# First products of chunk 0 in PSUM places 3, 0, 1, 2 behind filler matmuls, and a new order of calls on five engines

## The chip, the cores and the metric

One Trainium2 chip; the kernel runs as one program on its 8 cores, each core with an eighth of the batch and no exchange between cores. The metric is the device time of the slowest core in microseconds (us); lower is better. Each core has TensorE (PE, matrix products into PSUM, which has 8 banks of 512 fp32 columns), VectorE (DVE), ScalarE (ACT), GpSimd (POOL, which works on SBUF alone here) and SyncE (SP, which issues most of the DMAs). Each engine works through its own instruction list in order and waits on semaphores that other engines raise.

## The reference

A two-layer graph attention network over 128 graphs of 64 nodes with 256 features, then a feed-forward block, two layer norms and a residual:

```python
def _gat_heads(x, adj, W, a):
    Wh = jnp.einsum('bnf,hfo->bhno', x, W)
    f1 = jnp.einsum('bhno,ho->bhn', Wh, a[:, :O])
    f2 = jnp.einsum('bhno,ho->bhn', Wh, a[:, O:])
    e = f1[:, :, :, None] + f2[:, :, None, :]
    e = jnp.where(e > 0, e, LEAKY_ALPHA * e)
    e = jnp.where(adj[None, None] > 0, e, NEG_INF)
    attn = jax.nn.softmax(e, axis=-1)
    return jnp.einsum('bhnm,bhmo->bhno', attn, Wh)

h = jax.nn.elu(_gat_heads(x, adj, W_heads, a_heads))      # 4 heads of 256
h = jnp.transpose(h, (0, 2, 1, 3)).reshape(B, N, -1)
out = jax.nn.elu(_gat_heads(h, adj, W_out[None], a_out[None])[:, 0])
y = jnp.maximum(out @ w1 + b1, 0.0) @ w2 + b2 + out
# layer norm of y with ln_gamma, ln_beta; then x = layernorm(x + that)
```

## The kernel before

A core has 16 graphs, laid out as 8 tiles of 128 rows (two graphs each) and 4 chunks (`CHUNKS`) of two tiles. Everything is fp32; large products are done as three fast products of a high part and a low part of each operand (`W_hi`, `W_lo` and so on): ScalarE copies to the high part (`w_high`, `x_high`, `h_high`, `wo_high`, all recorded at line 405), and GpSimd or VectorE subtracts it from the original for the low part (`w_low` line 295, `xt_low` line 832, `h_low` line 327).

Start. The attention vectors of three heads are brought to all rows by `a_spread` (line 1179: twelve matmuls, of `a_hi` and `a_lo`, into PSUM banks 0, 1 and 2). VectorE multiplies each with that head's weights and sums (`score_weights_v`, line 751). Chunk 0 goes another way than chunks 1 to 3: its products x W per head are computed directly by `first_product(h)` (lines 1249 to 1251, twelve matmuls each) in the PSUM bank `XW_BANKS[h]`, copied to SBUF by `xw_copy(h)`, and used by `first_attend(t, h)` (line 1264) with the transposed attention of tile `t`, which ScalarE's `pt_copy` (tile 0) and VectorE's `pt_copy` (tile 1, line 828) take out of PSUM. Before the change `first_product` of heads 0 to 2 goes to banks 0 to 2, which `a_spread` has filled, and so waits until VectorE has read them (`scorew_out`). `score_terms(c)` (line 1203) needs all score weights; its result for chunk 0 reaches SBUF in VectorE's `f_copy(0)` (line 769), with which the attention of the first tiles begins. TensorE has filler products of constants (`warm_early`, `warm_scores`, lines 1413 and 1419, results unused): five calls before `a_spread`, four after it, and one behind `first_product(2)`.

Middle. For chunks 1 to 3, `attend(c, t, ft)` gives Y, which `y_high` and `y_low` split; `head_high` and `head_low` (lines 1289 to 1297) give the heads; `h_exps`, `h_ramp`, `h_finish` apply the ELU; `h_high` and `h_low` split it; `project_high` and `project_low` (lines 1316 to 1322) multiply with the second layer's weights.

End. The second layer's tiles are taken in five runs (`RUNS`, tiles 0-1, 2-3, 4-5, 6, 7), each through attention, feed-forward and the two norms. Per run, `stats`, `join` and `root` or `inverse` give mean and 1/sqrt. For runs 0, 1 and 2 (`NORM_ON_ACT`) VectorE computes a shift (`shift_2`, line 987) and ScalarE normalizes (`norm_act`, line 545); for runs 3 and 4 VectorE does (`norm_2`, line 997), after ScalarE's `root_2` (line 563) and VectorE's `inverse_v2` (line 903). SyncE stores the five runs in the order 0 to 4, and each store first waits for its run:

```python
            for j in range(len(RUNS)):
                if j in NORM_ON_ACT:
                    sp.wait_ge(y_scaled, NORM_ON_ACT.index(j) + 1)
                else:
                    sp.wait_ge(y_ready, j + 1 - len(NORM_ON_ACT))
                sp.dma_start(out[:, run_tiles(j)], xr[:, run_tiles(j)]).then_inc(stored, 16)
```

The order of work on each engine is that of a list of calls written out by hand at the end of each engine's block (ScalarE from line 578, VectorE from 1001, TensorE from 1433, GpSimd from 356).

Of the kernel before, what the change touches and what calls it, by code (L numbers as in the profile page):

```python
# [13 lines left out]
P = 128  # L14
# [19 lines left out]
def build(nc, x_nodes, x_cols, x_rows, W_first, W, W_last_t, W_out, w12, a_rows, rows3, out_rows, out):  # L34
    CHUNKS, (N2, G, F) = x_cols.shape[0], x_nodes.shape[1:]
    HD, _, FT, O = W.shape[0] + 1, *W.shape[1:]
# [9 lines left out]
    with ExitStack() as ctx:  # L46
# [73 lines left out]
        XW_BANKS = (0, 1, 2, 0)  # L120
# [157 lines left out]
        def _(pool):  # L278
# [79 lines left out]
            w_low(1)  # L358
            w_low(2)
            w_low(3)  # L360
            wo_low(0)
            zeros()
            wo_low(1)
            spread_late_f2(3)
            x_low(1)
            h_low(0, 0)
            wo_low(2)
            h_low(0, 1)
            h_low(0, 2)
            less_max(3)  # L370
            wo_low(3)
            h_low(0, 3)
            spread_late_f2(4)
# [3 lines left out]
            h_low(1, 2)  # L377
            x_low(3)
            h_low(1, 3)
            h_low(2, 0)  # L380
            add_b2(0)
            h_low(2, 1)
            h_low(2, 2)
            add_beta()
            h_low(2, 3)
            inverse_1(0)
            h_low(3, 0)
            add_b2(1)
            h_low(3, 1)
# [4 lines left out]
            add_b2(2)  # L394
            inverse_2(1)
            add_b2(3)
# [4 lines left out]
        def _(act):  # L401
# [178 lines left out]
            w_high(1)  # L580
            w_high(2)
            w_high(3)
            xw_copy(0)
            score_weights_copy()
            xw_copy(1)
# [4 lines left out]
            exp_1(1)  # L590
            x_high(1)
            pt_copy()
            xw_copy(2)
            wo_high(1)
            xw_copy(3)
            exp_1(2)
            wo_high(2)
            x_high(2)
            h_exps(0, 0)
            h_exps(0, 1)  # L600
            h_ramp(0, 0)
            pt_high(2, 0)
            pt_high(2, 1)
            h_high(0, 0)
            h_exps(0, 2)
            h_ramp(0, 1)
            h_ramp(0, 2)
            h_exps(0, 3)
            h_high(0, 1)
            h_ramp(0, 3)  # L610
            h_high(0, 2)
            y_high(1, 0)
            y_high(1, 1)
            wo_high(3)
            h_high(0, 3)
# [3 lines left out]
            h_ramp(1, 0)  # L619
            w_copy(0, 0)  # L620
            w_copy(0, 1)
            pt_high(3, 0)
            pt_high(3, 1)
            h_exps(1, 1)
            h_high(1, 0)
            h_ramp(1, 1)
            h_exps(1, 2)
            h_high(1, 1)
            h_ramp(1, 2)
            h_exps(1, 3)  # L630
            scores_2(0)
            h_ramp(1, 3)
            h_high(1, 2)
            y_high(2, 0)
            h_high(1, 3)
            exp_2(0)
            y_high(2, 1)
            pt2_copy(0)
            o_exps(0)
            exp_1(4)  # L640
# [1025 lines left out]
```

## Time and profile before

| | |
|---|---|
| median of 3 runs | 109.26 us (109.2 to 110.78) |
| span in the profiled execution, slowest core | 108.1 us |
| spans of the 8 cores | 106.3 to 108.1 us |
| TensorE busy | 98.5 us (91%) |
| VectorE / ScalarE / GpSimd busy | 82.9 / 79.7 / 57.8 us |

The profile covers one execution on its slowest core, core 1. The median lies 1.2 us above its span (start and end of the program lie around the span). A busy TensorE is not one at its peak, since the ends of its matmuls are modelled: the distance between the starts of successive matmuls tells its pace. Matmuls of plain fp32 operands appear as two passes, so one filler product is two rows.

### The profile page before, as it was taken

To read this page: it belongs to the slowest core of one execution; us is meant where nothing else is said; L and a number is where in the kernel's file an instruction comes from. 1 tells how busy PE (TensorE), PEld (TensorE's weight loads), DVE (VectorE), ACT (ScalarE), POOL (GpSimd) and SP (SyncE) were. 2 spreads that over 40 slices of the span, in tenths; PEclk is the share of its full clock that TensorE was granted. 3 is DMA by queue.
4 is the path that set the end of the run, shared out by engine and by line. 5 is a ranking of instruction groups with operands and counts; after the bars stand their busy time and mean duration, and the time that the engine had idled before them with its cause. 6 is when DMAs were issued, how large, how long until landed. Compare 5 with 4: busy or idle time off the path is not lost. (4 is left out here: it accounts for less than half of the span.)

```text
span 108.1 us, 2085 instructions; the slowest of 8 cores (106.3 to 108.1 us)
## 1 busy us (share of the span) xinstructions
PE 98.5 (91%) x702; PEld 91.1 (84%) x702; DVE 82.9 (77%) x247; ACT 79.7 (74%) x168; POOL 57.8 (53%) x51
## 2 busy tenths in 40 slices
PE   4599999999999999999999999999999999899600
PEld 4599996999699999799999999999999998669300
DVE  3469347986899779799693599793997789987991
ACT  4244329799998989899359999878798766838860
POOL 4064406439789899659403559952078771056000
PEclk9999999999999999999999999999999999999995
DMA  2989999997000000000000000000000002000025
GB/s 33 263 165 331 262 314 318 329 356 297 24 0 6 3 0 0 0 6 0 0 0 0 0 0 6 0 0 0 0 9 3 0 0 100 0 0 0 6 108 183
DMA packets 3195, 8.44 MB, mean 78 GB/s; under 512 B 360, under 2 KB 624, under 8 KB 2928
## 3 DMA queue, kind: packets, MB, share of 16 engines
q1 hardware_dynamic: 3168, 8.29, 24.9%
q8 instruction: 6, 0.10, 0.4%
q14 instruction: 5, 0.04, 0.1%
q10 hardware_dynamic: 16, 0.01, 0.1%
HBM read 7.25 MB, written 1.05 MB: 77 GB/s over the span
## 5 line engine op out<-in xcount | busy, mean ns | idle before, releaser
L327 POOL TENSOR_TENSOR h_lo<-h_full,h_hi 128x512 fp32r<-128x512 f32 x16 | 21.1, 1324 | 18.9 <-ACT h_hi L405 17.5
L1316 PE MATMUL ps<-Wo_hi,h_hi 128*128 128x256 f32 x64 | 17.0, 292 | 0.2 <-ACT h_hi L405 0.2
L1317 PE MATMUL ps<-Wo_lo,h_hi 128*128 128x256 f32 x64 | 16.3, 282 | 0.0
L1289 PE MATMUL ps<-Y_hi,W_hi 128*128 128x256 f32 x48 | 12.7, 292 | 0.0
L1316 PEld LDWEIGHTS ps<-Wo_hi,h_hi 128*128 128x128 f32 x64 | 12.1, 188 | 0.4 <-issue 0.4
L847 DVE SCALAR_TENSOR_TENSOR h_full<-h_full,ps 128x512 f32<-128x512 f32 x16 | 10.8, 683 | 2.0 <-ACT h_full L485 1.7
L1290 PE MATMUL ps<-Y_hi,W_lo 128*128 128x256 f32 x48 | 12.2, 281 | 0.0
L1317 PEld LDWEIGHTS ps<-Wo_lo,h_hi 128*128 128x128 f32 x64 | 12.1, 189 | 0.1
L1322 PE MATMUL ps<-Wo_hi,h_lo 128*128 128x256 f32 x64 | 11.8, 289 | 0.0
L480 ACT ACTIVATE h_full<-ps 128x512 f32<-128x512 f32 x16 | 9.4, 595 | 3.1 <-PE ps L1297 3.0
L485 ACT ACTIVATE h_full<-h_full,ones 128x512 f32<-128x512 f32 x16 | 11.4, 721 | 0.2
L405 ACT ACTIVATE h_hi<-h_full 128x512 fp32r<-128x512 f32 x16 | 9.9, 624 | 0.4 <-DVE h_full L847 0.4
L300 POOL TENSOR_TENSOR Wo_lo<-place_Wo,Wo_hi 128x512 fp32r<-128x512 f32 x4 | 5.2, 1288 | 8.7 <-ACT Wo_hi L405 8.7
L1322 PEld LDWEIGHTS ps<-Wo_hi,h_lo 128*128 128x128 f32 x64 | 9.4, 189 | 0.1
L1289 PEld LDWEIGHTS ps<-Y_hi,W_hi 128*128 128x128 f32 x48 | 9.0, 188 | 0.1
L1290 PEld LDWEIGHTS ps<-Y_hi,W_lo 128*128 128x128 f32 x48 | 9.1, 189 | 0.1
L842 DVE TENSOR_TENSOR Y_lo<-ps,Y_hi 128x1024 fp32r<-128x1024 f32 x6 | 7.3, 1222 | 1.2 <-ACT Y_hi L405 1.2
L1405 PE MATMUL ps<-w_sb,place_W 128*128 128x256 f32 x32 | 8.0, 388 | 0.1
L1383 PE MATMUL ps<-place_xT,w_sb 128*128 128x256 f32 (+1 forms) x40 | 7.9, 340 | 0.0
L1297 PE MATMUL ps<-Y_lo,W_hi 128*128 128x256 f32 x48 | 7.8, 285 | 0.0
L307 POOL TENSOR_TENSOR x_lo<-place_x,x_hi 128x1024 fp32r<-128x1024 f32 x3 | 7.6, 2535 | 0.0
L295 POOL TENSOR_TENSOR W_lo<-place_W,W_hi 128x512 fp32r<-128x512 f32 x4 | 4.3, 1090 | 6.0 <-ACT W_hi L405 6.0
(141 smaller groups left out, 287.4 us busy)
## 6 DMA issues: line engine op xcount, KB each, us to landing
place_x<-in_x_nodes SPq DMA_DIRECT2D x3, 512.0 KB, 13.2
place_xT<-in_x_cols SPq DMA_DIRECT2D x4, 256.0 KB, 9.3
place_Wo<-in_W_out SPq DMA_DIRECT2D x1, 1024.0 KB, 10.1
xr<-in_x_rows SPq DMA_DIRECT2D x1, 1024.0 KB, 18.1
place_W<-in_W SPq DMA_DIRECT2D x3, 256.0 KB, 5.4
out<-xr SPq DMA_DIRECT2D x3, 256.0 KB, 2.0
w_sb<-in_w SPq DMA_DIRECT2D x1, 512.0 KB, 13.9
rows_sb<-in_rows SPq DMA_DIRECT2D x1, 384.0 KB, 14.3
```

Source lines behind the costliest of these rows:

```text
L327: g_.tensor_sub(h_lo[:, h], h_full[:, h], h_hi[:, h].bitcast(F32)).then_inc(h_lo_s, 1)
L405: return s_.activation(dst, src, ACT.Copy)
L480: s_.activation(h_full[:, h], ps[:, h], ACT.Exp).then_inc(h_exp, 1)
L485: s_.activation(h_full[:, h], h_full[:, h], ACT.Relu, bias=ones[:, 0:1], scale=-1.0).then_inc(h_min, 1)
L847: v_.scalar_tensor_tensor(h_full[:, h], h_full[:, h], -1.0, ps[:, h], ALU.mult, ALU.max).then_inc(h_elu, 1)
L1289: mm(place, W_hi[:, h, ft, o], Y_hi[:, ft, h], start=ft == 0 and ot == 0, stop=False)
L1290: mm(place, W_lo[:, h, ft, o], Y_hi[:, ft, h], start=False, stop=False)
L1316: mm(place, h_hi[:, h, n], Wo_hi[:, h * OT + i], start=h == 0 and i == 0, stop=False)
L1317: mm(place, h_hi[:, h, n], Wo_lo[:, h * OT + i], start=False, stop=False)
L1322: ins = mm(ps[:, 4 + t, 0:WC], h_lo[:, h, n], Wo_hi[:, h * OT + i], start=False, stop=h == HD - 1 and i == OT - 1)
L1383: ins = mm(h1_place(j, ft), w1_sb[:, ot, ft * P:(ft + 1) * P], oT[:, r, ot], start=ot == 0, stop=ot == OT - 1)
L1405: ins = mm(ps[:, FFN_BANKS[j], i * O:(i + 1) * O], h1[:, t, ft], w2_sb[:, ft], start=ft == 0 and not SUM_ON_PE[j], stop=ft == FT - 1)
```

## The change

It does four things.

1. `XW_BANKS` becomes `(3, 0, 1, 2)`. The first product of head 0 goes to bank 3, which nothing has used, and waits for no score weights; that of head h waits for `scorew_out` h. `first_attend(t, h)` then needs the copies up to h+1 (two for head 0, where it needed all four). `score_terms(2)` and `(3)`, which use bank 3, wait for the first copy.
2. `a_spread` issues its six `a_hi` products first, which need only `a_hi`, then waits for `a_lo` and issues the other six.
3. The filler: six calls before `a_spread` (five before), five behind it (four), none behind `first_product(2)` (one). `warm_scores` goes.
4. The lists of calls of ScalarE, VectorE, GpSimd and TensorE are in a new order almost throughout. No call other than filler is added or taken away, and SyncE's list is the same.

```diff
-        XW_BANKS = (0, 1, 2, 0)
+        XW_BANKS = (3, 0, 1, 2)
...
                 pe.wait_ge(s_const_v, 3)
+                pe.wait_ge(arow_hi, 1)
+                for h in range(HD - 1):
+                    for w in range(2):
+                        j = h * 2 + w
+                        mm(ps[:, h, w * O:(w + 1) * O], pick[:, j:j + 1].broadcast_to([P, P]), a_hi, start=w == 0, stop=False)
                 pe.wait_ge(arow_lo, 1)
...
+                if TERM_BANKS[c] == XW_BANKS[0]:
+                    pe.wait_ge(xw_out, 1)
...
-                if h < HD - 1:
-                    pe.wait_ge(scorew_out, h + 1)
-                else:
-                    pe.wait_ge(xw_out, 1)
+                if h:
+
+                    pe.wait_ge(scorew_out, h)
...
-                pe.wait_ge(xw_out, HD if h == 0 else h + 1)
+
+                pe.wait_ge(xw_out, min(h + 2, HD))
...
             first_product(2)
-            warm_scores(1)
             score_terms(2)
+            score_terms(3)
             att_transpose(0)
+            att_transpose(1)
             first_product(3)
-            att_transpose(1)
-            score_terms(3)
-            first_attend(0, 1)
             first_attend(0, 0)
             first_attend(1, 0)
+            first_attend(0, 1)
             first_attend(1, 1)
             first_attend(0, 2)
```

On VectorE `xt_low` now stands ahead of `score_weights_v(0)`, and `f_copy(2)` ahead of `pt_copy`. Two steps of VectorE with two SBUF inputs, `less_max_1(4)` and `scale_1(4)`, have moved against GpSimd's list.

TensorE at the start of the program, before the change (`a_hi`, `a_lo`: the attention vectors; `block_ones`: filler; `xT0_hi`: chunk 0):

```order
L1413 MATMUL ps<-block_ones 128x128 [waits const_v]
L1419 MATMUL ps<-block_ones 128x128 [waits const_v] x2
L1413 MATMUL ps<-block_ones 128x128 [waits const_v] x2
L1179 MATMUL ps<-a_hi,pick 128x256 [waits arow_lo,const_v]
L1179 MATMUL ps<-a_hi,pick 128x256
L1179 MATMUL ps<-a_lo,pick 128x256 x2
...
L1413 MATMUL ps<-block_ones 128x128 [waits const_v] x3
L1419 MATMUL ps<-block_ones 128x128 [waits const_v]
L1249 MATMUL ps<-W_hi,xT0_hi 128x256 [waits scorew_out,xt0_lo,wsplit_lo]
```

The same place after the change:

```order
L1418 MATMUL ps<-block_ones 128x128 [waits const_v] x6
L1178 MATMUL ps<-a_hi,pick 128x256 [waits arow_hi,const_v]
L1178 MATMUL ps<-a_hi,pick 128x256 x5
L1183 MATMUL ps<-a_lo,pick 128x256 [waits arow_lo]
L1183 MATMUL ps<-a_lo,pick 128x256 x5
L1418 MATMUL ps<-block_ones 128x128 [waits const_v] x5
L1253 MATMUL ps<-W_hi,xT0_hi 128x256 [waits xt0_lo,wsplit_lo]
```

One more filler call stands on each side of `a_spread`, the spread begins on `a_hi` alone, and the first product no longer waits for `scorew_out`.

ScalarE at the end of its list, the difference from the last `relu` on (line 557 is `root_1`, line 563 `root_2`, line 545 `norm_act`; `xr` is the output tile, `nm2` and `rs2` shift and scale):

```order
 L574 ACTIVATE place_W<-ps,place_W 128x128 x2
-L557 ACTIVATE ve1<-mv1,eps_sb 128x1
-L545 ACTIVATE xr<-xr,nm2,rs2 128x256 x2
+L557 ACTIVATE ve1<-mv1,eps_sb 128x1 x2
 L563 ACTIVATE ve2<-mv2,eps_sb 128x2
-L557 ACTIVATE ve1<-mv1,eps_sb 128x1
 L545 ACTIVATE xr<-xr,nm2,rs2 128x256 x2
 L563 ACTIVATE ve2<-mv2,eps_sb 128x1 x2
+L545 ACTIVATE xr<-xr,nm2,rs2 128x256 x2
 L46 UNCONDITIONAL_BRANCH
```

`norm_act(1)` has moved behind `root_1(4)` and `root_2(2)`, and `norm_act(2)` behind `root_2(3)` and `root_2(4)`, to the very end.

VectorE near the end of its list, after the change (line 907 `stats_2(4)`, 903 `inverse_v2`, 915 `join_2(4)`, 987 `shift_2(2)`, 997 `norm_2(3)` and `norm_2(4)`):

```order
L907 BN_STATS st<-xr 128x6 [waits ln1_4]
L903 RECIPROCAL rs<-ve 128x2 [waits root2_done]
L913 MEMSET spare 128x1 [waits ln2_4]
L915 BN_AGGR mv<-st 128x2
L903 RECIPROCAL rs<-ve 128x1 [waits root2_done]
L987 SCALAR_TENSOR_TENSOR nm<-mv,rs 128x2 [waits inv2_v]
L997 TENSOR_SCALAR xr<-xr,mv,rs 128x256 [waits inv2_v]
L903 RECIPROCAL rs<-ve 128x1 [waits root2_done]
L997 TENSOR_SCALAR xr<-xr,mv,rs 128x256 [waits inv2_v]
```

The two small steps of run 2 (the reciprocal of width 2 and the shift) stood before `stats_2(3)`, around `gamma_1(4)`, and now stand behind `stats_2(4)` and behind `join_2(4)`.

## Rows read from the trace of the kernel before

**Rows 1.** Spans of single cores and their granted TensorE clock
```profile
core 1: 108.1 us, clock 0.987
...
core 7: 106.6 us, clock 0.980
```

**Rows 2.** Core 1, two stretches: length, busy us per engine, PEclk, DMA share, GB/s
```profile
5.00:10.00 5.00, 5.00 (x24) 5.00 (x25) 4.09 (x17) 2.31 (x4) 2.19 (x3) 1.00 0.88 237
...
30.00:40.00 10.00, 10.00 (x84) 9.89 (x84) 8.61 (x12) 9.20 (x16) 9.27 (x9) 1.00 0.01 2
```

**Rows 3.** Core 1, timeline of TensorE: start us, us, engine, line, [idle before]
```profile
2.84 1.06 PE L1413 MATMUL ps<-block_ones 128*128 128x128 f32 x4
4.99 0.77 PE L1179 MATMUL ps<-a_hi,pick 128*128 128x256 f32 x2 [1.08 <-DVE mask L739]
...
7.69 1.48 PE L1413 MATMUL ps<-block_ones 128*128 128x128 f32 x6
...
9.25 0.56 PE L1249 MATMUL ps<-W_hi,xT_hi 128*128 128x256 f32 x1
```

**Rows 4.** Core 7, timeline of TensorE at the start
```profile
4.20 0.77 PE L1179 MATMUL ps<-a_hi,pick 128*128 128x256 f32 x2 [0.30 <-DVE a_lo L735]
...
6.89 0.83 PE L1413 MATMUL ps<-block_ones 128*128 128x128 f32 x6
...
7.71 0.36 PE L1249 MATMUL ps<-W_hi,xT_hi 128*128 128x256 f32 x1
```

**Rows 5.** Core 1, timeline of VectorE at the start
```profile
4.11 0.28 DVE L733 CAST a_hi<-a_sb 8x256 fp32r<-8x256 f32 x1 [1.88 <-DMA a_sb<-in_a_rows]
...
6.34 0.42 DVE L751 CUSTOM_DVE_ANT_0 e_all<-place_W,ps 128x256 f32<-128x256 f32 x1 [0.90 <-PE ps L1179]
...
7.71 1.25 DVE L832 TENSOR_TENSOR xT_lo<-place_xT,xT_hi 128x512 fp32r<-128x512 f32 x1
...
14.26 0.17 DVE L769 COPY f<-ps 128x16 f32<-128x16 f32 x1 [2.57 <-PE ps L1203]
```

**Rows 6.** Core 7, timeline of VectorE: the same copy
```profile
12.51 0.17 DVE L769 COPY f<-ps 128x16 f32<-128x16 f32 x1 [2.17 <-PE ps L1203]
```

**Rows 7.** Core 1, timeline of TensorE: filler, then the first attends
```profile
19.47 0.38 PE L1419 MATMUL ps<-block_ones 128*128 128x128 f32 x2
19.69 0.96 PE L1203 MATMUL ps<-score_w,place_xT 128*128 128x8 f32 x8
...
23.22 3.14 PE L1264 MATMUL ps<-att0T,h_full 128*128 128x128 f32 x24
```

**Rows 8.** Core 1, timeline of VectorE: copy of tile 1's attention, then f
```profile
22.68 1.25 DVE L828 COPY att0T<-ps 64x128 f32<-64x128 f32 x4
23.96 0.19 DVE L769 COPY f<-ps 128x32 f32<-128x32 f32 x1
```

**Rows 9.** Core 1, timeline of ScalarE: a step of the start, then the end
```profile
5.43 0.63 ACT L405 ACTIVATE xT_hi<-place_xT 128x512 fp32r<-128x512 f32 x1
...
95.39 0.28 ACT L405 ACTIVATE att2T<-ps 128x128 f32<-128x128 f32 x1 [1.00 <-PE ps L1349]
...
102.36 0.29 ACT L563 ACTIVATE ve<-mv,eps_sb 128x2 f32<-128x2 f32 x1 [0.44 <-DVE mv L915]
102.57 0.28 ACT L557 ACTIVATE ve<-mv,eps_sb 128x1 f32<-128x1 f32 x1
103.36 1.09 ACT L545 ACTIVATE xr<-xr,nm,rs 128x256 f32<-128x256 f32 x2 [0.52 <-DVE nm L987]
...
104.82 0.29 ACT L563 ACTIVATE ve<-mv,eps_sb 128x1 f32<-128x1 f32 x1 [0.19 <-DVE mv L915]
```

**Rows 10.** Core 1, SyncE: third and last store; 128 KB stores, us to landing
```profile
104.47 0.33 SPq L274 DMA_DIRECT2D out<-xr  x1
...
105.83 0.33 SPq L274 DMA_DIRECT2D out<-xr  x1
...
out<-xr SPq DMA_DIRECT2D x2, 128.0 KB, 1.9
```

**Rows 11.** Core 1, timeline of SyncE's queue: two loads back to back
```profile
0.74 0.38 SPq L243 DMA_DIRECT2D place_W<-in_W_first  x1
1.17 0.42 SPq L246 DMA_DIRECT2D place_xT<-in_x_cols  x1
```

**Rows 12.** Core 1, one line each: durations ns min/median/max of L804 and L821
```profile
L804 DVE TENSOR_TENSOR e_all<-e_all,nmx x2: 684/1397/2110, 21.9 to 49.3; 128x512 f32<-128x512 f32 x2
...
L821 DVE TENSOR_TENSOR e_all<-e_all,z x5: 418/691/1134, 20.0 to 56.1; 128x512 f32<-128x512 f32 x3, 128x256 f32<-128x256 f32 x2
```

More of the change, by code:

```diff
@@ L590, in _ @@
             exp_1(1)
+            xw_copy(1)
+            wo_high(1)
+            wo_high(2)
+            wo_high(3)
+            xw_copy(2)
+            pt_copy()
+            exp_1(2)
             x_high(1)
-            pt_copy()
-            xw_copy(2)
-            wo_high(1)
             xw_copy(3)
-            exp_1(2)
-            wo_high(2)
-            x_high(2)
[L599 to L612, printed above, removed]
+            h_exps(0, 0)
+            h_ramp(0, 0)
+            h_exps(0, 1)
+            pt_high(2, 0)
+            h_high(0, 0)
+            pt_high(2, 1)
+            h_ramp(0, 1)
+            h_exps(0, 2)
+            h_ramp(0, 2)
+            h_high(0, 1)
+            h_exps(0, 3)
+            h_high(0, 2)
+            h_ramp(0, 3)
+            y_high(1, 0)
+            x_high(2)
+            h_high(0, 3)
             y_high(1, 1)
-            wo_high(3)
-            h_high(0, 3)
             exp_1(3)
@@ L685, in _ @@
             w_copy(3, 0)
-            norm_act(0)
             ot_copy(2)
+            scores_2(3)
             w_copy(3, 1)
-            scores_2(3)
             exp_2(3)
@@ L695, in _ @@
             exp_2(4)
+            norm_act(0)
             pt2_copy(4)
@@ L703, in _ @@
             root_1(3)
+            root_1(4)
+            root_2(2)
             norm_act(1)
-            root_2(2)
-            root_1(4)
-            norm_act(2)
             root_2(3)
             root_2(4)
+            norm_act(2)
         @block.vector
@@ L1003, in _ @@
             mask()
+            xt_low()
             score_weights_v(0)
-            xt_low()
             score_weights_v(1)
@@ L1144, in _ @@
             join_1(3)
+            shift_2(1)
             stats_2(2)
+            inverse_v1(3)
             gamma_1(3)
-            inverse_v1(3)
             stats_1(4)
@@ L1151, in _ @@
             residual_1(3)
-            inverse_v2(2)
             gamma_1(4)
-            shift_2(2)
             inverse_v1(4)
@@ L1159, in _ @@
             stats_2(4)
+            inverse_v2(2)
             join_2(4)
             inverse_v2(3)
+            shift_2(2)
             norm_2(3)
@@ L1413, in warm_early @@
                     mm(ps[:, 5, 0:P], block_ones, block_ones, start=True, stop=True)
-            def warm_scores(n):
-                pe.wait_ge(s_const_v, 2)
-                for i in range(n):
-                    mm(ps[:, 3, 0:P], block_ones, block_ones, start=True, stop=True)
             def warm_y(n):
@@ L1511, in _ @@
-            project_high(1, 1, 2)
             project_low(1, 1, 1)
             attend(2, 1, 1)
+            project_high(1, 1, 2)
+            score_spread_2(0)
+            head_high(2, 0, 0)
+            head_high(2, 1, 0)
+            head_high(2, 1, 1)
+            project_low(1, 1, 0)
             project_low(1, 1, 2)
+            head_high(2, 0, 1)
             project_high(1, 0, 3)
+            project_low(1, 0, 1)
             att2_transpose(0)
+            head_high(2, 3, 0)
+            head_high(2, 2, 0)
```

329 lines of the change are left out of this document (159 added, 170 removed).

## The prediction

> **What bounds the kernel now.** I read the cores first. The slowest core has 108.1 us, core 7 has 106.6 [rows 1], so 1.5 us of the result belong to something that happens on one core. Then TensorE's stretches: from 30 to 40 us it is busy for all 10.00 us with 84 matmuls, VectorE for 8.61 and ScalarE for 9.20 [rows 2]; the reader should see that TensorE waits for nobody there, and that the others have little room. Then TensorE's timeline at the start. On core 1 the twelve products of `a_spread` begin at 4.99 us, the filler behind them at 7.69, and the first product at 9.25 [rows 3]; on core 7 the same three stand at 4.20, 6.89 and 7.71 [rows 4]. VectorE's `f_copy(0)` follows at 14.26 on core 1 and at 12.51 on core 7 [rows 5, 6], and from there both cores need about the same to the end: 108.1 - 14.26 = 93.8 and 106.6 - 12.51 = 94.1 us. So the end is set by when chunk 0 gets going on the latest core, by what TensorE then has to do, and by the tail.
>
> Why is core 1 late? Its `a_hi` starts at 4.11 us, after a wait of 1.88 for the DMA of the attention vectors [rows 5]. TensorE had run out of filler (the last ends at 2.84 + 1.06 = 3.90) and idled for 1.08 us [rows 3]; core 7 idled for 0.30 [rows 4]. And the pace differs: the six filler rows on core 1 take from 7.69 to about 8.97, 0.21 us each, on core 7 they take (0.83 together) about 0.11 each. The granted clock reads 1.00 on core 1 from 5 to 10 us [rows 2], but a spacing of 0.21 against 0.11 is the lower of TensorE's two levels (1.2 GHz) against the higher (2.4 GHz). Core 7 rose at about 6.9 us after a pause of 0.30, core 1 only after 9.25, after one of 1.08.
>
> **The change, part by part.**
>
> *Start.* The spread needs only `a_hi`: ready at 4.11 + 0.28 = 4.39, plus 0.15 for the hand-over (before, 4.84 to 4.99) = 4.55. A sixth filler call (0.42 at the low level) ends at 4.33, under that wait, so it costs core 1 nothing and cuts its pause from 1.08 to about 0.2. Twelve products take 4.99 to 7.69 = 2.70, so the spread ends at 7.25. Five filler calls follow: at the low level 5 x 0.42 = 2.1, to 9.35; at the high level 5 x 0.22 (one call from 19.47 to 19.69 [rows 7]) = 1.1, to 8.35. With a pause of 0.2 I take core 7 as the nearest row: the higher level from about 7 us, first product at 8.35. What else gates it: `xt_low` now runs first on VectorE, behind ScalarE's copy, which ends at 5.43 + 0.63 = 6.06 [rows 9], for 1.25 us [rows 5], so to 7.35; no gate. `f_copy(0)` came 12.51 - 7.71 = 4.80 after the first product on core 7, so now 13.15 instead of 14.26: **-1.1 us** on core 1. The score weights are ready in time: three heads at 7.71 - 6.34 = 1.37 each from 7.35 end at 11.46, and `score_terms(0)` starts about 1.0 before `f_copy(0)`, at 12.15. The other end of this term is the low level kept to the end of the filler: 9.35 against 9.25, **+0.1**. On the other cores, where `a_hi` came early, both extra calls count, 0.42 + 0.22 to 0.42; core 7 would go from 12.51 to at most 13.0, still not behind core 1.
>
> That `first_product` leaves the banks of the spread is worth nothing by itself on core 1: before, it started right behind the filler, not at a wait.
>
> *Chunk 0's attends.* The filler behind `first_product(2)` goes: 19.69 - 19.47 = **-0.22** [rows 7]. The first attends start 0.22 earlier, at 23.0, at 3.14 / 6 = 0.52 each. Tile 1's now comes second, at 23.52, and needs VectorE's copy of tile 1's attention, which ends at 22.68 + 1.25 = 23.93 [rows 8], with `f_copy(2)` (0.19) now ahead of it. Before, tile 1 came third, at 24.26, and waited for nothing. So TensorE stalls for 23.93 - 23.52 = **+0.41**, between 0 (VectorE's list is otherwise quicker there) and 0.6 (with the 0.19).
>
> *The tail.* TensorE's last stretch holds the same steps in nearly the same order. ScalarE's does not. Before, `norm_act(2)` ran from 103.36 for 1.09, its store was issued at 104.47, and the last store at 105.83 followed run 4, which VectorE finished then [rows 9, 10]. Now `norm_act(2)` stands behind `root_2(4)`, which cannot start before `join_2(4)`: 104.82 [rows 9]. Small steps follow each other on ScalarE by 0.2 (102.36 to 102.57), and VectorE's `shift_2(2)`, behind `join_2(4)`, is ready by about then, so `norm_act(2)` runs from about 104.82 + 0.2 = 105.0 to 106.1. VectorE saves 0.15 by moving the two small steps of run 2 and I give that back: 106.0. SyncE stores in the order of the runs, so the store of run 2 goes at 106.05, and those of runs 3 and 4, whose data are ready by 105.8 as before, queue behind it at the spacing of back-to-back issues, 1.17 - 0.74 = 0.43 [rows 11]: 106.9 instead of 105.83, **+1.07**. The landing adds 1.9 as before [rows 10]. The lower end is 0 if `norm_act(2)` is not behind the other two; the upper 1.4, where three stores in a row also slow each other's landing.
>
> `norm_act(0)`, also moved later on ScalarE, falls where it idled for 1.00 us ahead of `pt2_copy(4)` [rows 9], and costs nothing; without that cover it would delay that copy by up to its 1.09. The other moves change which engine waits in the middle, where TensorE is without gaps already; they can only keep that or spoil it. I take 0 for them, between -0.3 (the few pauses there are) and +0.8.
>
> *Two SBUF inputs against GpSimd.* `less_max_1(4)` took 2.11 us beside a GpSimd step where the same instruction took 0.68 elsewhere, and `scale_1(4)` 1.13 against 0.69 [rows 12]. The Trainium skill, page "SBUF — State Buffer", section "Who interferes with whom", says that such a step and a GpSimd step that reads SBUF exclude each other for a whole instruction, so the moves could return all of it. Together that is 1.43 + 0.44 = 1.9 us of VectorE, and `xt_low`'s 1.25 may hold 0.5 more (VectorE's steps of that width take 0.68 to 0.69). But TensorE kept its pace through these moments, so I count none.
>
> *Sum.* -1.1 - 0.22 + 0.41 + 1.07 = +0.16 on the profiled execution, 108.1 to 108.3; the median is 1.2 above it, so **109.4 us**.
>
> **The rivals.**
>
> A, the above: start gained, tail lost, 109.4; with its own bounds 108.8 to 110.0. For it: both are read from rows and lists. Chance 0.43.
>
> B, slower than before: the clock of the latest core does not rise earlier, or another core is now the late one. Place: the filler behind the spread. Price: the start term becomes about 0, so 109.26 + 0.1 - 0.22 + 0.41 + 1.07 = 110.6. It decides against A once the first product on the slowest core starts after 9.1. For it: core 1 did stay low once [rows 3], and all other cores gain filler. Against it: the pause shrinks. 0.20.
>
> C, the tail does not cost: `norm_act(2)` hides or the stores land together. 109.4 - 1.07 = 108.3. Against it: SyncE's waits are in order. 0.22, because no row of before shows it.
>
> D, stalls in the middle: ScalarE, 92% busy from 30 to 40 us [rows 2], now has the wide step `x_high(2)` ahead of `y_high(1, 1)`, and TensorE takes `head_high(1, 0, 1)` right behind the attends. One such wait costs at most that step's time, about twice the 0.63 of a step of half its width [rows 9]; it decides (over 2%, above 111.4) if the chunks together add 2.0. 111.7. 0.08.
>
> E, the sharing with GpSimd is on the path after all (the rule above): all of 1.43 + 0.44 + 0.56 = 2.4 us comes back, 109.4 - 2.4 = 107.0. Against it: TensorE without gaps. 0.07.
>
> **How the numbers follow.** Likeliest is A, 109.4. The range of 80% takes A whole, C with its lower bound, and B: 108.1 to 110.8. Two per cent, about what a measurement of this kernel can tell from no change, is 107.1 and 111.4: faster only in E (0.05), slower in D (0.07), the rest 0.88.
>
> **What would show it.** Right: the first product on the slowest core near 8.4, `f_copy(0)` near 13.1, a wait of about 0.4 among the first attends, the last ScalarE step ending after VectorE's, and three stores 0.43 apart. Wrong: `norm_act(2)` ending before `norm_2(4)`; the first product after 9.1; TensorE rows with waits between 30 and 90 us; or a slowest core that is not core 1 and late for another reason.

## The result, and the profile after

The changed kernel takes 111.96 us (median of 4; 111.5 to 113.0), beside 109.75 for the kernel before in the same rounds: ratio 1.027, 95% interval 1.019 to 1.035. Timed again beside other kernels it was 112.28 against 109.22, ratio 1.029 (1.026 to 1.032). The forecast was 109.4, 108.1 to 110.8: no change. It is slower by more than the range allowed. Medians here are over all timed runs, while the ratios use the fast runs alone, without those in which a core or a die runs some per cent longer whatever the kernel, so a ratio is not always that of the two medians.

First the cores of the changed kernel, span and granted clock:

```profile
core 0: 109.1 us, clock 0.985
core 1: 108.8 us, clock 0.987
...
core 5: 109.6 us, clock 0.976
...
core 7: 108.6 us, clock 0.982
```

Beside [rows 1]: before, one core stood at 108.1 and the other seven at 106.3 to 106.8; now all eight are at 108.6 or more. So it is not one core that lost: seven cores are later by 2.0 to 2.9 us, and core 1 by only 0.7, because it had been late before. For each core I split the span at `f_copy(0)` on VectorE and at the last group of products on TensorE (L1405, now L1410):

| | before | after |
|---|---|---|
| first product starts, us (without core 1) | 7.1 to 7.8 | 7.1 to 8.2 |
| start to `f_copy(0)`, mean (without core 1) | 12.5 | 12.4 |
| `f_copy(0)` to the last products | 86.3 on all eight | 87.4 to 87.6; core 5 88.5 |
| last products to the end, median | 7.7 | 9.1 |
| last end of ScalarE / VectorE behind the start of the last products | 4.56 / 5.25 | 5.41 / 5.12 |

Start 0, middle +1.05, tail +1.4. How the middle grew can be read at points that both lists reach with the same products done (core 7, us from `f_copy(0)`): behind the heads of chunk 1 and its first projection, 29.5 before (41.97 on the core's clock) and 29.7 after (41.84); behind `ffn_out(1)` and `project_high(3, 1, 0)`, 69.0 (81.53) and 69.8 (81.97); at the start of `ffn_in(2)`, 75.75 (88.26) and 76.87 (89.03). So the changed kernel is later by 0.2 near 42 us, by 0.8 to 1.0 near 82 us (a first product that starts 0.19 late after `ffn_out(1)` falls on the other side of the mark) and by 1.1 at 89 us. Most of the loss is made between 42 and 82 us.

On core 1 of the changed kernel, at the start (VectorE's row, then TensorE's):

```profile
2.75 0.28 DVE L733 CAST a_hi<-a_sb 8x256 fp32r<-8x256 f32 x1 [0.52 <-DMA a_sb<-in_a_rows]
```

```profile
3.98 1.63 PE L1178 MATMUL ps<-a_hi,pick 128*128 128x256 f32 x6
...
6.69 1.40 PE L1418 MATMUL ps<-block_ones 128*128 128x128 f32 x10
7.84 0.36 PE L1253 MATMUL ps<-W_hi,xT_hi 128*128 128x256 f32 x1
```

The attention vectors were there at 2.75, not at 4.11 as in [rows 5]. The late block on which the start term rested did not come in this execution, so there was nothing to win.

The middle, on the same core: TensorE's waits (in us, times, longest), and its rows at the second of them.

```profile
PE ps L1294 <- ACT Y_hi L405: 0.4, 1, 0.4
PE ps L1294 <- DVE Y_lo L842: 0.3, 1, 0.3
```

```profile
68.56 0.40 PE L1327 MATMUL ps<-Wo_hi,h_lo 128*128 128x256 f32 x2
69.38 0.39 PE L1294 MATMUL ps<-Y_hi,W_hi 128*128 128x256 f32 x1 [0.42 <-ACT Y_hi L405]
```

Without a wait the next product starts 0.24 behind the start of such a pair (two at 0.12); here 69.38 - 68.56 = 0.82, so the wait costs 0.58, more than the 0.42 it is listed with: the list counts from the modelled end of the pair, 68.56 + 0.40 = 68.96. Who is late shows in ScalarE's rows: `exp_2(1)`, then `h_high(2, 3)`, then `y_high(3, 1)`, for which `head_high(3, 0, 1)` waits. The kernel before also has `exp_2(1)` ahead of `y_high(3, 1)`. But there the four instructions of `exp_2(1)` start at 64.31 on core 7, 51.8 behind `f_copy(0)`; now they start at 65.84, 53.7 behind it, since ScalarE first stands 0.41 us for TensorE's `score_spread_2(1)` and 0.63 for VectorE, and `h_high(2, 3)` has come in between.

```profile
66.34 1.42 ACT L520 ACTIVATE att<-e_all,nmx 64x64 f32<-64x64 f32 x4 [0.63 <-DVE nmx L859]
67.79 0.63 ACT L405 ACTIVATE h_hi<-h_full 128x512 fp32r<-128x512 f32 x1
68.32 1.01 ACT L405 ACTIVATE Y_hi<-ps 128x1024 fp32r<-128x1024 f32 x1
```

The first wait, at 33.46 (0.47 more than the usual 0.12 behind the product at 32.87), is `head_high(1, 0, 0)` for `y_low(1, 0)`, which itself stood idle for ScalarE (VectorE's row):

```profile
32.09 1.23 DVE L842 TENSOR_TENSOR Y_lo<-ps,Y_hi 128x1024 fp32r<-128x1024 f32 x1 [0.29 <-ACT Y_hi L405]
```

The tail, on core 7 (ScalarE's last two steps; VectorE's last; SyncE's queue; landing of the two 128 KB stores and the 256 KB ones):

```profile
103.67 0.29 ACT L563 ACTIVATE ve<-mv,eps_sb 128x1 f32<-128x1 f32 x1 [0.28 <-DVE mv L915]
103.87 1.08 ACT L545 ACTIVATE xr<-xr,nm,rs 128x256 f32<-128x256 f32 x2
```

```profile
104.24 0.41 DVE L997 TENSOR_SCALAR xr<-xr,mv,rs 128x256 f32<-128x256 f32 x1
```

```profile
104.97 0.81 SPq L274 DMA_DIRECT2D out<-xr  x2
...
out<-xr SPq DMA_DIRECT2D x2, 256.0 KB, 2.3
out<-xr SPq DMA_DIRECT2D x2, 128.0 KB, 2.5
```

`norm_act(2)` is ScalarE's last step, the store of run 2 goes at 104.97, and those of runs 3 and 4, whose data are complete by 104.65, queue behind it at 0.4 to 0.5 us each, the last at 105.8. From the start of the last products that is 6.3 us instead of 5.3 [rows 10], and from the last issue to the end of the span 2.8 instead of 2.4 (medians over the cores): 1.0 and 0.4, which is the tail's 1.4.

### The profile page after: what moved, and what is told of

It reads as the page before. It is cut to its first block and busy times, and to the rows that moved or that the text cites. A ratio compares the mean times of both kernels' runs of the same rounds, so it can differ in the third digit from the quotient of the medians.

```text
span 109.1 us, 2091 instructions; the slowest of 8 cores (108.6 to 109.6 us)
## 1 busy us (share of the span) xinstructions
PE 98.0 (90%) x704; PEld 90.8 (83%) x704; DVE 81.5 (75%) x247; ACT 79.7 (73%) x168; POOL 57.6 (53%) x51
## 3 DMA queue, kind: packets, MB, share of 16 engines
HBM read 7.25 MB, written 1.05 MB: 76 GB/s over the span
## 5 line engine op out<-in xcount | busy, mean ns | idle before, releaser
L1321 PE MATMUL ps<-Wo_hi,h_hi 128*128 128x256 f32 x64 | 17.5, 299 | 0.0
L1410 PE MATMUL ps<-w_sb,place_W 128*128 128x256 f32 x32 | 7.9, 385 | 0.2 <-ACT place_W L569 0.2
L307 POOL TENSOR_TENSOR x_lo<-place_x,x_hi 128x1024 fp32r<-128x1024 f32 x3 | 8.1, 2684 | 0.0
L336 POOL TENSOR_TENSOR place_x<-place_x,rows_sb 128x512 f32<-128x512 f32 (+1 forms) x5 | 5.6, 1126 | 4.0 <-DVE place_x L885 4.0
L1410 PEld LDWEIGHTS ps<-w_sb,place_W 128*128 128x128 f32 x32 | 5.7, 189 | 1.6 <-ACT place_W L569 0.6
```

The lines of the kernel that those rows point to most:

```text
L307: g_.tensor_sub(x_lo[:, c % 2], x_sb[:, c * G:(c + 1) * G], x_hi[:, c % 2].bitcast(F32)).then_inc(xsplit_lo, 1)
L1321: mm(place, h_hi[:, h, n], Wo_hi[:, h * OT + i], start=h == 0 and i == 0, stop=False)
L1410: ins = mm(ps[:, FFN_BANKS[j], i * O:(i + 1) * O], h1[:, t, ft], w2_sb[:, ft], start=ft == 0 and not SUM_ON_PE[j], stop=ft == FT - 1)
```

## The experiments

"Middle" is `f_copy(0)` to the last products, "tail" the last products to the end of the span (medians over the cores); times are medians of timed runs, ratios are to the kernel before in the same rounds.

**1. The tail alone.** Taken back in the changed kernel, and put alone into the kernel before:

```diff
# changed kernel, ScalarE (and inverse_v2(2), shift_2(2) early on VectorE)
             root_1(3)
-            root_1(4)
+            norm_act(1)
             root_2(2)
-            norm_act(1)
+            root_1(4)
+            norm_act(2)
             root_2(3)
             root_2(4)
-            norm_act(2)
```

> The changed kernel, with the last calls of ScalarE (root_1, root_2, norm_act of runs 1 to 4) and the two small VectorE steps of run 2 back in the order of before. Theory: the tail is a part of the loss by itself. On core 7 the time from the last product's start to the end of the span grew from 7.6 to 9.1 us, so this takes about 1.5 us off the changed kernel's span and time, and leaves 1.0 us above before, which is in the middle. The recorded sum priced it at 1.07. Rival: all of the loss is in the middle of TensorE's list and the late ScalarE step is hidden by the DMA latency; then it stays within 0.3 us of the changed kernel.

Measured: 110.97 us, ratio 1.017 (1.012 to 1.023); middle 87.5, tail 7.9.

> The kernel before, with nothing changed but that same last stretch of ScalarE and VectorE, in the order of after. Theory: 1.5 us slower than before (ratio 1.014), the last two stores issued behind that of run 2, about 0.45 us apart, as in the changed kernel. The recorded sum would say 1.07 slower. Rival (the tail costs nothing by itself): no change.

Measured: 110.87 us, ratio 1.012 (1.006 to 1.019); middle 86.3, tail 9.1. The tail is worth 1.2 to 1.4 us in the spans of both kernels, and the middle stayed: this step stands by itself.

**2. How much of it is the queue.** The stores of the changed kernel in the order 0, 1, 3, 4, 2:

```diff
-            for j in range(len(RUNS)):
+            for j in (0, 1, 3, 4, 2):
```

> The changed kernel, with SyncE's stores in the order of runs 0, 1, 3, 4, 2, so that runs 3 and 4 do not wait for norm_act(2). It tells the two parts of the tail's price apart: the queue of stores behind the late one, and the late ScalarE step itself. If the queue makes most of it, the last issue is at the end of norm_act(2) instead of 0.97 us later and the span falls by about 1.0 to 1.3 us. If the late ScalarE step makes most of it, it falls by under 0.5.

Measured: 111.76 us, ratio 1.021 (1.017 to 1.026); tail 8.6. Only 0.5 of the 1.4 us comes back. By what was written before the run, that would make the late ScalarE step most of the price. The stores show another thing. The last issue (core 0, where the last products start at 100.31) is

```profile
105.82 0.45 SPq L274 DMA_DIRECT2D out<-xr  x1
```

5.5 behind the last products, where the changed kernel has 6.3 and the kernel before 5.3. So the queue held 0.8 of the 1.0 us by which the last issue was late. But the store that is now last is one of 256 KB, and it took 2.5 to 3.0 us to land on the eight cores, where the last 128 KB store took 1.9 to 2.3 before. This order gives back 0.8 in the issue and loses most of it again in the landing; it doesn't price the late `norm_act(2)` by itself.

**3. The start alone**, in the kernel before: the banks, the spread in two halves, the filler, `xt_low` first.

```diff
-        XW_BANKS = (0, 1, 2, 0)
+        XW_BANKS = (3, 0, 1, 2)
...
             first_product(2)
-            warm_scores(1)
```

> The kernel before with the start of the change alone: places 3, 0, 1, 2, a_hi products first, xt_low ahead of score_weights_v(0), six filler calls before and five behind the spread, none behind first_product(2); everything else in the order of before. Theory: about the same as before, within 0.3 us, since the first product is later by two filler calls (0.4 to 0.8 us) where the vectors come early, and one filler call and the wait for the score weights are gone. The recorded sum said 1.1 us faster, on a core whose vectors come late. Rival: the start itself is slower by 0.5 us or more.

Measured: 109.60 us, ratio 1.003 (1.000 to 1.007). Seven cores have a middle of 86.3, as before; core 1 has 88.3. The start brings nothing in the time. Its slowest core has 106.8 to 107.2 us in three of the four runs (108.0 in the fourth), where the kernel before has 107.2 to 108.1 in the seven runs beside it, but the time lies 2.5 us above the slowest core in those three, and 1.7 to 1.9 in the seven; more on this at the end of 7. What core 1 shows is taken up under 7.

Did the start do what it was made for, on a core whose vectors come late? One such core was profiled with the new start, core 7 of a kernel that comes later (the second repeated run under 6); VectorE's row, then TensorE's:

```profile
3.97 0.28 DVE L733 CAST a_hi<-a_sb 8x256 fp32r<-8x256 f32 x1 [1.73 <-DMA a_sb<-in_a_rows]
```

```profile
4.40 1.56 PE L1178 MATMUL ps<-a_hi,pick 128*128 128x256 f32 x6
...
7.53 0.37 PE L1253 MATMUL ps<-W_hi,xT_hi 128*128 128x256 f32 x1
```

Its first product starts at 7.53 and its `f_copy(0)` at 12.45, against 9.25 and 14.26 on core 1 before, with vectors only 0.14 earlier. So the start works where it is needed, on the one core that shows it.

**4. The waits for Y, by moving the late steps.** In the changed kernel `y_high(3, 1)` ahead of `exp_2(1)`; in a second kernel also `y_high(1, 0)` ahead of `h_ramp(0, 3)` and `y_low(1, 0)` ahead of `h_finish(0, 3)`; the third has the tail of before too. None of the three steps stood there in the kernel before, where they too come behind `exp_2(1)`, `h_ramp(0, 3)` and `h_finish(0, 3)`: this tries a third order, it doesn't bring the old one back.

```diff
# ScalarE
+            y_high(3, 1)
             exp_2(1)
             h_high(2, 3)
-            y_high(3, 1)
```

> The changed kernel with one edit on ScalarE: y_high(3, 1) stands before exp_2(1) and h_high(2, 3) again, instead of behind them. Theory (the middle lost its 1.05 us at two places where TensorE waits for the copies of Y, at 32.4 and at 68.1 us): the wait at 68.1 goes, the time from f_copy(0) to the last product falls from 87.4 by 0.4 to 0.6, to about 86.9, and the time falls by as much against the changed kernel, to about 111.4. Rival (the waits are only where a slower stretch shows, the loss is in TensorE's own order): the time from f_copy(0) to the last product stays 87.3 to 87.6, and the time 111.8 to 112.

Measured: 112.49 us, ratio 1.030 (1.024 to 1.036); middle 87.5. The middle stays, as the rival has it (the time lies 0.5 above what it gave), but not for its reason. The wait at 68 us is gone and another stands in its place, larger (core 1 of this kernel):

```profile
68.33 0.44 PE L1354 MATMUL ps<-ident,att 128*128 128x128 f32 x2 [0.58 <-ACT att L520]
```

> The changed kernel with three steps moved: y_high(3, 1) before exp_2(1) as in the run above, y_high(1, 0) before h_ramp(0, 3) on ScalarE, and y_low(1, 0) before h_finish(0, 3) on VectorE. Theory (both waits for Y are the middle's loss): from f_copy(0) to the last product 86.3 to 86.6 instead of 87.4, the time about 1.0 below the changed kernel, 110.9. Rival (the wait at 32.4 us only moves to the h copies that are now late): 86.8 to 87.0 and 111.3, as with the first edit alone.

Measured: 114.62 us, ratio 1.050 (1.044 to 1.055); middle 89.6. Both theories missed: the three moves cost another 2.2 us, nearly all of it by the two of chunk 1. Core 2 of this kernel, TensorE's waits in the stretch:

```profile
33.26 0.36 PE L1283 MATMUL ps<-att1T,x_hi 128*128 128x256 f32 x1 [0.74 <-DVE h_full L847]
35.14 0.38 PE L1294 MATMUL ps<-Y_hi,W_hi 128*128 128x256 f32 x1 [0.21 <-ACT Y_hi L405]
40.28 0.66 PE L1239 MATMUL ps<-ident,e_all 128*128 128x128 f32 x4 [1.08 <-DVE e_all L821]
```

The step that gave way, `h_finish(0, 3)`, is what the attend just ahead of that head waits for, and the delay runs on to chunk 3's transposes at 40 us.

> The changed kernel with those three steps moved, and the tail in the order of before (norm_act(2) ahead of root_2(3) and root_2(4), the two small VectorE steps of run 2 early). Theory (start about 0, middle 1.05, tail 1.3 to 1.5, and they add): 86.3 to 86.6 from f_copy(0) to the last product, 7.6 to 8.2 behind it, and the time that of the kernel before within 0.3 us. Rival (something else in the change costs too): 0.5 us or more above the kernel before.

Measured: 113.13 us, ratio 1.033 (1.023 to 1.042); middle 89.6, tail 7.7. The tail comes back whole; the middle stays at the level of the run above.

**5. Which part of the program.** The lists of all engines can be cut at places where both orders have done the same calls. Each part of the new order alone, in the kernel before:

```diff
# parts, by TensorE's list: up to the heads of chunk 1 | up to project_high(3, 1, 0) | up to the tail
-            lists of before in this part, all four engines
+            lists of the changed kernel in this part
```

> The kernel before, with the first part of the program from the changed kernel on all engines (start, banks of the first product, filler, and all calls up to the heads of chunk 1 on TensorE, up to h_ramp(1, 0) on ScalarE, h_finish(1, 0) on VectorE, h_low(1, 1) on GpSimd; about the first 36 us), everything behind it as before. Theory (the middle's 1.05 us are made by two waits for copies of Y, that at 32.4 us is in this part): from f_copy(0) to the last product 86.8 to 86.9 instead of 86.3, time 0.4 to 0.7 above before. Rival (the loss is behind 36 us): 86.3, no difference. Rival 2 (the parts fit only together, as moving single steps back suggests): over 87.5.

Measured: 111.79 us, ratio 1.023 (1.003 to 1.042); middle 88.15 on seven cores.

> The kernel before, with the second part alone from the changed kernel on all engines (from about 36 to about 70 us: from project_high(1, 1, 0) to att2_transpose(1) and the products around it, with y_high(3, 1) behind exp_2(1) on ScalarE). Theory: it holds the wait at 68.1 us, so from f_copy(0) to the last product 86.8 to 87.0 and the time 0.4 to 0.7 above before. Rival (the loss is all in the first part): 86.3. Rival 2: over 87.5.

Measured: 114.98 us, ratio 1.053 (1.035 to 1.070); middle 90.5 to 92.1.

> The kernel before, with the third part alone from the changed kernel (from about 70 us to the last join_1(4) on VectorE; the tail itself as before). Theory: no wait of after lies here, so 86.3 from f_copy(0) to the last product, and the time within 0.2 of before; where anything comes of norm_act(0) behind exp_2(4), it is here, and up to 0.2. Rival (the third part costs on its own): 86.6 or more.

Measured: 109.90 us, ratio 1.008 (1.003 to 1.013); middle 87.3.

The second rival of the first two is right: the parts cost 1.85, 4.2 to 5.8, and 1.0 us one by one, and 1.05 together. Waits that the changed kernel doesn't have name why (core 7 of the first and of the second kernel):

```profile
PE ps L1321 <- DVE g_all L762: 1.4, 1, 1.4
```

```profile
PE ps L1316 <- DVE g_all L762: 2.2, 1, 2.2
```

In the first kernel, at 42 us, `project_high(1, 0, 0)` waits for VectorE's sums `g_all`: VectorE's list of before has both `pt_low(3, ..)` ahead of the sums and stands 1.63 us for ScalarE there, while the new list takes the first two sums first. In the second, at 81 us, TensorE's new list has `project_high(3, 1, 0)` ahead of `ffn_out(1)`, and so asks earlier for sums that the old lists behind the seam deliver late. In the third a wait of 0.54 us for ScalarE's copy of `att2T` stands at 84.6 us. So a part of this schedule can't be priced by transplanting it. These three runs don't tell where the 1.05 us are; the points under the result do, by stretch.

**6. The waits for Y, hidden by TensorE's own work.** Nothing moves on the other engines; TensorE does something that is ready ahead of the product that waits.

```diff
# TensorE, changed kernel
             attend(1, 1, 1)
+            project_low(0, 0, 1)
+            project_low(0, 0, 2)
             head_high(1, 0, 0)
...
             project_low(2, 1, 0)
+            project_high(2, 0, 3)
             head_high(3, 0, 1)
```

> The changed kernel with four small moves on TensorE alone, nothing on the other engines: project_low(0, 0, 1) and project_low(0, 0, 2), whose inputs are ready by 31.0 us, stand ahead of head_high(1, 0, 0) (0.48 us of work in front of the wait at 32.4 us), and project_high(2, 0, 3), whose input is ready at 67.9, ahead of head_high(3, 0, 1) (0.48 us in front of the wait at 68.1). Theory (the middle's 1.05 us are these two waits with the restart behind them, 0.45 and 0.6): from f_copy(0) to the last product 86.4 to 86.7 instead of 87.4, time 0.7 to 1.0 below the changed kernel (ratio to before 1.017 to 1.020). Rival (the others are late anyway, and the wait moves to the next hand-over, as when ScalarE's steps were moved): 87.2 to 87.6 and no change of time.

Measured: 116.49 us, ratio 1.060 (1.047 to 1.073). An error of mine: I had read GpSimd's rows one head too early, and `project_low(0, 0, 2)` was not ready at all (core 1):

```profile
36.59 0.50 PE L1327 MATMUL ps<-Wo_hi,h_lo 128*128 128x256 f32 x2 [2.90 <-POOL h_lo L327]
```

Two more kernels carried the same line, one with the tail of before (115.23 us, ratio 1.046) and one that also had `score_terms(3)` behind `first_product(3)` again (115.39, ratio 1.049); of what they were to tell, only one thing can be read, under 7. Without `project_low(0, 0, 2)`:

> The changed kernel with one move on TensorE alone: project_high(2, 0, 3) ahead of head_high(3, 0, 1), 0.48 us of ready work in front of the wait at 68.1 us. Theory (the two waits for Y are the middle's loss): from f_copy(0) to the last product 86.8 to 86.9 instead of 87.4, time 0.4 to 0.6 below the changed kernel. Rival (the wait moves on to the next hand-over): 87.2 to 87.6.

Measured: 112.65 us (111.5 to 113.7), ratio 1.025 (1.019 to 1.032); middle 86.9 on all eight cores. The middle falls by 0.5 as the theory has it, with one move of one call.

> The same, and project_low(0, 0, 1) alone ahead of head_high(1, 0, 0), 0.24 us of work in front of the wait at 32.4 (project_low(0, 0, 2), which waited 2.9 us for GpSimd's h_low(0, 2) when it was moved too, stays where it is). Theory: 86.5 to 86.7, time 0.6 to 0.9 below the changed kernel. Rival: 87.2 to 87.6.

Measured: 112.58 us, ratio 1.025 (1.018 to 1.033); middle 86.8, and no wait for Y is listed any more. The second move brings 0.1, less than the 0.47 of the wait that it covers.

> Both moves and the tail in the order of before. Theory (start 0, middle 1.05, tail 1.5, and they add): 86.5 to 86.7 from f_copy(0) to the last product, 7.6 to 8.2 behind it, time 0 to 0.5 us above before. Rival: 87.2 or more and 1.5 us above before, as with the tail alone put back.

Measured: 110.35 us, ratio 1.015 (1.009 to 1.021); middle 86.8 to 86.9 on four cores and 87.1 to 87.6 on the others, tail 7.6; spans 106.7 to 107.4. The spans add up to within 0.5 of before; the time is 1.2 above it by the medians, 1.7 by the ratio.

The timed runs of these scatter by more than the effect, so the changed kernel and the one with both moves ran again side by side, in five rounds:

> The changed kernel itself, for a comparison on one chip with the next run. Both theories: ratio to before 1.02 to 1.03, from f_copy(0) to the last product 87.3 to 87.6 on cores without a wait for in_x_cols.

Measured: 112.28 us, ratio 1.029 (1.026 to 1.032).

> The changed kernel with project_low(0, 0, 1) ahead of head_high(1, 0, 0) and project_high(2, 0, 3) ahead of head_high(3, 0, 1), beside the changed kernel on the same chip. Theory (a wait of TensorE that goes shortens the time by as much): 0.5 to 0.6 us below the run above, ratio to before lower by 0.005. Rival (the time is set by something that the spans of the cores don't show): no difference to the run above, with spans 0.5 shorter.

Measured: 111.51 us, ratio 1.022 (1.018 to 1.027). The medians differ by 0.8 and the ratios by 0.006 (0.7 us), about the 0.5 to 0.6 of the middle. The intervals touch. The spans are clearer: the median core has 109.2 to 109.5 us in all six runs of the first and 108.5 to 108.8 in all six of the second. So the gain of the two moves in the spans is shown, and what it does to the time is likely.

**7. Single late cores.** The profile of the repeated run shows something that medians over the cores hide. From `f_copy(0)` to the first product of the second layer's projection, all 32 cores of the four kernels with the old first part take 14.86 us, but one (15.23). With the new first part the usual value is 13.87, since one attend now follows later and the filler is gone, but of the 112 cores of 14 kernels 22 are later by 0.3 or more and 9 by 1.0 to 2.1; in 7 of the 14 kernels at least one core is. Two causes show. One is a wait for a block of `in_x_cols` (core 5 of the changed kernel):

```profile
18.32 1.92 PE L1208 MATMUL ps<-score_w,place_xT 128*128 128x8 f32 x16 [0.89 <-DMA place_xT<-in_x_cols]
```

The 16 products are the eight of `score_terms(2)` and the eight of `score_terms(3)` behind it, and the wait stands ahead of the first: TensorE stands for the third block, that of `score_terms(2)`, not for the last. What exposes it is the filler that went from just ahead of `score_terms(2)`: on core 7 it is now reached 5.22 us behind `f_copy(0)` instead of 5.44. The other cause is that on some cores the granted clock then falls. Cores 6 and 3 of the repeated run, TensorE's waits on core 6 and both cores' stretches (PEclk is the third column from the end):

```profile
PE ps L1208 <- DMA place_xT<-in_x_cols: 0.2, 1, 0.2
```

```profile
18.00:24.00 6.00, 6.00 (x41) 6.00 (x41) 5.21 (x14) 5.18 (x11) 3.20 (x3) 0.72 1.02 344
...
18.00:24.00 6.00, 5.94 (x51) 5.72 (x50) 5.63 (x16) 5.88 (x13) 2.94 (x3) 1.00 1.02 352
```

TensorE is busy for all 6.00 us on core 6 and does 41 products, on core 3 51: the lower of its two levels for a part of the stretch, after short pauses between 12 and 18 us. That core ends its middle 1.1 us later. Core 1 of the start-alone kernel (under 3) is of this kind: 0.43 us of wait for the same block, clock 0.72, and 2.0 us late. Putting `score_terms(3)` back behind `first_product(3)` is no remedy: in that kernel core 0 waited 1.0 us for the same block, and on six cores the same stretch took 15.25, 1.4 more than 13.87, since `f_copy(2)` and with it VectorE's list then come late.

Does this explain a part of the loss? The spans of all cores, which every timed run of these rounds has, say no. The kernel before has late cores as well, from causes that its one profile doesn't show: of the 40 runs that enter the ratios 10 have a core 1.0 us or more above the median core, and of the 10 runs of the changed kernel 2. The slowest core stands at 107.3 us (median of the 40) and 109.6 (of the 10), so it lost 2.3, no more than the others. What is left lies outside the spans: the time is 1.7 to 2.0 us above the slowest core in every run of the kernel before (median 1.8), and 1.8 to 3.0 in the changed kernel (median 2.55). The start-alone kernel has 1.9 to 2.6, the kernel with both moves and the old tail 1.9 to 3.2, and the kernel with the third part alone, like before, 1.7 to 2.0. These 0.7 us lie before the first or behind the last instruction of the slowest core, and no view shows what they are.

## Why the prediction was wrong

- **Start, -1.1 us: wrong.** It was worked out right for the core and the execution that it was read from, and this was the mistake: "1.5 us of the result belong to something that happens on one core". Seven of eight cores already had their first product at 7.1 to 7.8, and with the new start they have it at 7.1 to 8.2. The start alone gave a ratio of 1.003. The numbers held a warning: 109.26 is only 1.2 above the 108.1 of core 1, while in 52 timed runs of this kernel with all spans on record the time lies 1.7 to 2.0 above the slowest core, however late that core is. By that the profiled execution took about 109.9, and a run of 109.26 had no core as late as 108.1. A late core is in the time of its own run, but the median run has its slowest core at 107.3, so no 1.1 us could be won there. On the one late core with the new start that was profiled, the mechanism came as written, and somewhat more strongly: its first product starts at 7.53 with vectors 0.14 earlier, where 8.35 was written (under 3). Rival B priced a start of 0 at 110.6, and it was on the right side, though for another reason (no late vectors rather than a clock that stays low).
- **Chunk 0's attends, -0.22 + 0.41: both came, the stall at half its size.** On core 1 of the changed kernel VectorE's copy for tile 1, then TensorE's first product of tile 1:

```profile
20.87 1.24 DVE L828 COPY att0T<-ps 64x128 f32<-64x128 f32 x4
```

```profile
22.21 0.35 PE L1269 MATMUL ps<-att0T,h_full 128*128 128x128 f32 x1
```

That product starts 0.10 behind the copy's end and 0.32 behind the product before it (21.89), where the others of an attend follow each other by 0.11: a stall of 0.21, on five of eight cores, which no list of waits shows, since the modelled ends cover it. It is smaller than 0.41 because VectorE came to the copy 8.22 us behind `f_copy(0)` instead of 8.42 [rows 5, 8]. With the first product of the projection the sign turns: the kernel before waited there for `h_high` (0.2 us listed), the changed one has another attend behind it and doesn't. By then, at about 27 us, it is 0.35 ahead.
- **The middle, taken as 0 between -0.3 and +0.8: the step that failed most.** It grew by 1.05 on every core, with the 0.35 of the attends already in it, so the rest lost 1.4. Two waits for Y hold 0.47 and 0.58 of that. This is the mechanism of rival D (a head of TensorE waits for a copy of Y that stands behind something wide on ScalarE), at other places than the one it named, and below the 2.0 us from which it was to decide. Moving one ready product of TensorE ahead of the second took 0.5 of the 1.05 away, which shows that cause; the first gave 0.1. Of the 0.5 that then remain (core 7 of the kernel with both moves, at the points given under the result), 0.1 is there at 42 us and 0.3 to 0.5 at 82 us, in small pieces, and no run shows what they are. The sentence "the other moves change which engine waits in the middle, where TensorE is without gaps already; they can only keep that or spoil it" was right, and should have led to a sum with a price above nothing: a list that is new almost throughout was given the value of its best case.
- **Tail, +1.07: mechanism right, size off.** The order of ends, the queue of three stores and the last issue, 1.0 later, came as written. What was mis-sized is "the landing adds 1.9 as before": 1.9 was core 1's figure, and over the eight cores the last store took 1.9 to 2.3 before (median 2.0) and 2.1 to 2.8 after (median 2.4). Measured +1.2 to +1.4, the upper end that was given. Rival C is out.
- **Contention with GpSimd, counted none: right.** Of the two steps, `less_max_1(4)` fell from 2.11 to 0.69 and `scale_1` kept one long instance, now 1.40 (one line each, core 1; beside [rows 12]):

```profile
L804 DVE TENSOR_TENSOR e_all<-e_all,nmx x2: 691/692/692, 20.2 to 48.1; 128x512 f32<-128x512 f32 x2
...
L821 DVE TENSOR_TENSOR e_all<-e_all,z x5: 412/758/1401, 18.6 to 52.5; 128x512 f32<-128x512 f32 x3, 128x256 f32<-128x256 f32 x2
```

`xt_low` took 0.77 instead of 1.25, near the 0.5 that was reckoned. VectorE's busy time on core 1 fell from 82.9 to 81.2 us, and that bought nothing. The rule of the Trainium skill, page "SBUF — State Buffer", section "Who interferes with whom", that VectorE's step with two SBUF inputs and a GpSimd step that reads SBUF shut each other out for a whole instruction, agrees with core 1's trace before the change (VectorE, then GpSimd):

```profile
49.33 2.11 DVE L804 TENSOR_TENSOR e_all<-e_all,nmx 128x512 f32<-128x512 f32 x1
```

```profile
48.51 2.39 POOL L307 TENSOR_TENSOR x_lo<-place_x,x_hi 128x1024 fp32r<-128x1024 f32 x1
```

The step of VectorE starts 0.82 behind GpSimd's and ends 0.54 behind its end; now it starts at 48.08, while GpSimd stands idle. Rival E is out: the edit did what it says, off the path.
- **What the filler covered: not foreseen.** I read the removal of the filler behind `first_product(2)` as a gain of 0.22, and did not ask whether the third block of `in_x_cols` is there when `score_terms(2)` comes earlier. On most cores it is; core 5 waited 0.89 us.

The sum by what was measured: start 0, middle +1.05, tail +1.35, together 2.4 in a core's span (median 106.6 to 109.1, +2.5). The slowest core of a run goes from 107.3 to 109.6 (+2.3), and the time lies 0.7 further above it, together 3.0; the medians say +2.2 in the first rounds and +3.1 in the repeated ones. Those 0.7 us were in no term of the forecast, and their cause stays open. They are also most of what the kernel with both moves and the old tail still loses: its slowest core has 107.4 to 108.2, and its time lies 1.9 to 3.2 above it. No version here beats the kernel before.

## What to carry to other kernels

Price a start-up gain by how late the slowest core is in the median run, not in the one profiled execution, and compare time and spans first: a stall of one core in one execution need not be in the median at all. Where a schedule leaves the bounding engine without gaps, a new order of everything is a risk with a price, to be read from who now stands behind which wide step; and a wait found there was better hidden here by moving a ready product of the bounding engine than by moving steps of the others, where it came back larger; whether the product is ready has to be read first, as the one that wasn't cost 2.9 us. Before a filler is taken out, ask which load it gives time to. At the very end, ask of each store when its data come, what it holds up in the queue, and how large the last one is.

## What the runs showed of the hardware

- With the same lists, the stretch between two marks repeats to 0.06 us over the eight cores (86.29 to 86.35 before), so an effect of 0.1 us can be read in the profile of one execution where the times scatter by 1 us.
- A wait costs TensorE more than its listed length, which counts from a modelled end: 0.42 listed, 0.58 in the spacing of the products; a stall of 0.21 was not listed at all.
- The time of a run lies above the span of its slowest core by 1.7 to 2.0 us in 52 runs of the kernel before, and by 1.8 to 3.0 in 10 of the changed kernel.
- A pause of 0.2 to 0.6 us, in the stretch in which TensorE does many short products, was followed by a granted clock of 0.72 to 0.74 over the next 6 us on some cores and by none on others (core 0 of the repeated run waited 0.5 and core 5 of the changed kernel 0.89, and both kept 1.00). One of 2.9 us at 37 us was followed by a lower clock on core 2 (0.86 from 30 to 40 us, 0.97 from 40 to 50) and not on core 1.
- The last 128 KB store took 1.9 to 2.3 us to land before (median 2.0), 0.5 us behind another of 128 KB, and 2.1 to 2.8 (median 2.4) as the third of a queue 0.4 to 0.5 us apart that a 256 KB one leads. A 256 KB store at the end of such a queue took 2.5 to 3.0.
